# Transformer layer on one core: values in sixteen transfers, two x buffers, GELUs in two groups

## What was changed

The value transfers become sixteen of 32 partitions each (before: four of 128), with plain token order, so that the permuting copy `xnT_v` on ScalarE goes. x has two buffers instead of one and a kept copy, so that `keep_x` on ScalarE goes too. SyncE issues the second shift ahead of the values and of the next x. `hidden` has twelve buffers instead of six. On ScalarE GELUs 0 to 5 stand together, then exponentials 4 to 9, then GELUs 6 to 11, and the second norm stands ahead of the next pair's first exponential. TensorE's order follows.

```diff
--- before.py
+++ after.py
@@ -85,7 +85,7 @@
 WIDTHS = [512, 512, 512, 512, 256]
 NSU = len(SCORE_UNITS)
 NVU = NSU
-HIDS = 6
+HIDS = NCH
 
 
 KEY_SUMS = [(1, (0, 448), (0, 2), 1), (1, (448, 512), (0, 1), 6), (2, (0, 384), (0, 2), 2),
@@ -165,8 +165,7 @@
         bg_col = sb("bg_col", [8, 1])
 
 
-        xs = sb("xs", [P, TT, C])
-        x_keep = sb("x_keep", [P, TT, C])
+        xs = [sb(f"xs{n}", [P, TT, C]) for n in range(2)]
         x_res = sb("x_res", [P, TT, C])
         stats = sb("stats", [P, TT, 6])
         moments = sb("moments", [P, TT, 2])
@@ -175,8 +174,6 @@
         center = sb("center", [P, TT])
         xn = sb("xn", [P, TT, C])
         xnT = sb("xnT", [P, TOK])
-
-        xnT_v = sb("xnT_v", [P, TOK])
         q_parts = sb("q_parts", [P, 3, TOK], BF16)
         k_parts = sb("k_parts", [P, 3, TOK], BF16)
         q_rest = sb("q_rest", [P, TOK])
@@ -245,8 +242,7 @@
         bias_cols = sem("bias_cols")
         w_split = sem("w_split")
 
-        x_loaded = sem("x_loaded")
-        x_kept = sem("x_kept")
+        x_loaded = [sem(f"x_loaded{n}") for n in range(2)]
         x_added = sem("x_added")
         x_stats = sem("x_stats")
         x_moments = sem("x_moments")
@@ -256,7 +252,6 @@
         xn_ready = sem("xn_ready")
         xnT_ps = sem("xnT_ps")
         xnT_ready = sem("xnT_ready")
-        xv_ready = sem("xv_ready")
         q_ps = sem("q_ps")
         k_ps = sem("k_ps")
         v_ps = sem("v_ps")
@@ -312,7 +307,7 @@
         GATE_STEPS = 9
         NSP, NVP, NMP, NKP = 2 * NSU, 2 * NVU, 2 * NMAX, 2 * NKS
 
-        STACK_IN, SHIFT_IN = 16 * (2 * TERMS + 1), 16 * NR
+        STACK_IN, SHIFT_IN, V_IN = 16 * (2 * TERMS + 1), 16 * NR, 16 * G * (P // KB)
         NC_DMA, NWA_DMA, NW_DMA = 1, 2, 9
         x_pairs = x.rearrange("(n s) (t p) c -> n p (s t) c", s=2, p=P)
         out_pairs = out.rearrange("(n s) (t p) c -> n p (s t) c", s=2, p=P)
@@ -337,9 +332,9 @@
         def _(sp):
             def load_x(p):
 
-                reuse(sp, xn_ready, p)
-                reuse(sp, x_kept, p)
-                sp.dma_start(xs[:, :, :], pair_of(x_pairs, p)).then_inc(x_loaded, 16)
+                reuse(sp, xn_ready, p - 1)
+                reuse(sp, x_added, p - 1)
+                sp.dma_start(xs[p % 2][:, :, :], pair_of(x_pairs, p)).then_inc(x_loaded[p % 2], 16)
 
             def row(v):
                 return v.rearrange("(a n) -> a n", a=1)
@@ -384,8 +379,9 @@
 
                 sp.wait_ge(v_ready, p + 1)
                 reuse(sp, pv, NVP * (p - 1))
-                for i in (0, 2, 1, 3):
-                    sp.dma_start(v_diag[p % 2][KB * i:KB * i + KB, :, :, :], v_tok[:, i, :, :]).then_inc(v_in, 16)
+                for q in range(P // KB):
+                    for i in (0, 2, 1, 3):
+                        sp.dma_start(v_diag[p % 2][KB * i:KB * i + KB, q, :, :], v_tok[KB * q:KB * q + KB, i, :, :]).then_inc(v_in, 16)
 
             def shift(p, b):
 
@@ -402,10 +398,11 @@
             def step(p):
                 if p + 1 < PAIRS:
                     front(p + 1)
+                shift(p, 1)
+                if p + 1 < PAIRS:
                     values(p + 1)
                 if p + 2 < PAIRS:
                     load_x(p + 2)
-                shift(p, 1)
                 if p + 1 < PAIRS:
                     shift(p + 1, 0)
                 if p:
@@ -455,9 +452,9 @@
 
             def residual(p):
 
-                pool.wait_ge(x_kept, p + 1)
+                pool.wait_ge(x_loaded[p % 2], 16 * (p // 2 + 1))
                 reuse(pool, x2_ready, p)
-                pool.tensor_tensor(x_res[:, :, :], x_keep[:, :, :], bp[:, None, :].to_broadcast([P, TT, C]), ALU.add).then_inc(x_added, 1)
+                pool.tensor_tensor(x_res[:, :, :], xs[p % 2][:, :, :], bp[:, None, :].to_broadcast([P, TT, C]), ALU.add).then_inc(x_added, 1)
 
             def add_expert(p, e):
 
@@ -532,9 +529,9 @@
                 return last
 
             def front_norm(p):
-                act.wait_ge(x_loaded, 16 * p + 16)
+                act.wait_ge(x_loaded[p % 2], 16 * (p // 2 + 1))
                 reuse(act, xnT_ps, p)
-                normalise(xn, xs, rstd, center, x_center, p).then_inc(xn_ready, 1)
+                normalise(xn, xs[p % 2], rstd, center, x_center, p).then_inc(xn_ready, 1)
 
             def second_norm(p):
                 act.wait_ge(x2_ready, p + 1)
@@ -545,19 +542,6 @@
                 act.wait_ge(xnT_ps, p + 1)
                 reuse(act, v_ps, p)
                 nc.scalar.activation(xnT[:, :], up_ps[0][:, :], ACT.Copy).then_inc(xnT_ready, 1)
-
-            def front_v(p):
-
-                reuse(act, v_ps, p)
-                act.wait_ge(xnT_ready, p + 1)
-                nc.scalar.activation(xnT_v[:, :].rearrange("c (t s q) -> c t q s", t=TT, s=KB),
-                                     xnT[:, :].rearrange("c (t q s) -> c t q s", t=TT, s=KB), ACT.Copy).then_inc(xv_ready, 1)
-
-            def keep_x(p):
-
-                act.wait_ge(x_loaded, 16 * p + 16)
-                reuse(act, x_added, p)
-                nc.scalar.activation(x_keep[:, :, :], xs[:, :, :], ACT.Copy).then_inc(x_kept, 1)
 
             def front_qk(p, n):
 
@@ -626,33 +610,27 @@
                 if more:
                     front_qk(p + 1, 0)
                     front_qk(p + 1, 1)
-                    front_v(p + 1)
                 if prev:
                     weight_rows(f)
-                if more:
-                    keep_x(p + 1)
-                if prev:
-                    for n in range(4):
+                if prev:
+                    for n in range(5):
                         gelu(f, n)
                 max_rows(p, 1)
-                exp(p, 4)
-                exp(p, 5)
-                if prev:
-                    for n in range(4, 8):
+                if prev:
+                    gelu(f, 5)
+                for n in range(4, NSP):
+                    exp(p, n)
+                if prev:
+                    for n in range(6, 9):
                         gelu(f, n)
-                for n in range(6, NSP):
-                    exp(p, n)
-                if prev:
-                    gelu(f, 8)
-                    gelu(f, 9)
                 if more:
                     max_rows(p + 1, 0)
                 if prev:
-                    gelu(f, 10)
-                    gelu(f, 11)
+                    for n in range(9, NCH):
+                        gelu(f, n)
+                second_norm(p)
                 if more:
                     exp(p + 1, 0)
-                second_norm(p)
                 first_half(p)
                 if more:
                     exp(p + 1, 1)
@@ -664,8 +642,6 @@
             front_x(0)
             front_qk(0, 0)
             front_qk(0, 1)
-            front_v(0)
-            keep_x(0)
             act.wait_ge(bias_ps, 2)
             nc.scalar.activation(b1_col[:, :], att[:, 8:8 + NCH], ACT.Copy).then_inc(bias_cols, 1)
             nc.scalar.activation(bg_col[:, :], att[0:8, 32:33], ACT.Copy).then_inc(bias_cols, 1)
@@ -704,8 +680,8 @@
                 last.then_inc(mom_sem, 1)
 
             def front_stats(p):
-                dve.wait_ge(x_loaded, 16 * p + 16)
-                layernorm_stats(xs, stats, x_stats, moments, x_moments, p)
+                dve.wait_ge(x_loaded[p % 2], 16 * (p // 2 + 1))
+                layernorm_stats(xs[p % 2], stats, x_stats, moments, x_moments, p)
 
             def front_qk(p, n):
 
@@ -721,7 +697,7 @@
             def front_v(p):
 
                 dve.wait_ge(v_ps, p + 1)
-                reuse(dve, v_in, 16 * G * p)
+                reuse(dve, v_in, V_IN * p)
                 by_head = v_tok[:, :, :, :].rearrange("p n t c -> p (n t c)")
                 out = bass.AP(tensor=by_head.tensor, offset=by_head.offset, ap=[by_head.ap[0], (TT * C + D, G), (KB, TT * G), (1, D)])
                 nc.vector.tensor_tensor(out, up_ps[1][:, :].rearrange("p (a i d) -> p i a d", i=G, d=D),
@@ -963,9 +939,8 @@
 
             def front_v(p):
                 pe.wait_ge(qk_rest, 2 * p + 1)
-                pe.wait_ge(xv_ready, p + 1)
                 for t in range(TT):
-                    last = mm(up_ps[1][:, t * C:t * C + C], xnT_v[:, t * P:t * P + P], wa[:, 2 * C:3 * C], start=True, stop=True)
+                    last = mm(up_ps[1][:, t * C:t * C + C], xnT[:, t * P:t * P + P], wa[:, 2 * C:3 * C], start=True, stop=True)
                 last.then_inc(v_ps, 1)
 
             def maxima(p, b, lo, hi, banks=(max_ps,)):
@@ -1037,7 +1012,7 @@
                 b, u = divmod(k, NVU)
                 pe.wait_ge(exps, NSP * p + NSU * b + u + 1)
                 if u == 0:
-                    pe.wait_ge(v_in, 16 * G * (p + 1))
+                    pe.wait_ge(v_in, V_IN * (p + 1))
 
                     pe.wait_ge(y_ready, 2 * p + 1) if b else reuse(pe, xl_ready, p)
                 for j, off, gg in SCORE_UNITS[u]:
@@ -1161,59 +1136,57 @@
 
                 maxima(p, 1, 5, NMAX)
                 if prev:
+                    up(f, 4)
```

(77 more changed lines are left out.)

## The program it belongs to

```python
def attn(x, W_attn, b_attn, W_proj, b_proj):          # x: layernorm of the input
    q, k, v = jnp.split(x @ W_attn + b_attn, 3, axis=2)
    ...                                               # to [B, H, T, 8], rotation of q and k
    att = jnp.einsum('bhqd,bhkd->bhqk', q, k) * (1.0 / math.sqrt(hd))
    att = jax.nn.softmax(jnp.where(causal, att, -jnp.inf), axis=-1)
    y = jnp.einsum('bhqk,bhkd->bhqd', att, v)
    return y.transpose(0, 2, 1, 3).reshape(B, T, C) @ W_proj + b_proj

def ffn(x, Wg, bg, W1, b1, W2, b2):                   # x: layernorm of the residual
    topk_w, topk_idx = jax.lax.top_k(jnp.einsum('bsd,de->bse', x, Wg) + bg, 2)
    topk_w = jax.nn.softmax(topk_w, axis=-1)
    combine = jnp.sum(jax.nn.one_hot(topk_idx, 6) * topk_w[..., None], axis=-2)
    h = jax.nn.gelu(jnp.einsum('bsd,edh->ebsh', x, W1) + b1[:, None, None, :], approximate=False)
    y = jnp.einsum('ebsh,ehd->ebsd', h, W2) + b2[:, None, None, :]
    return jnp.einsum('ebsd,bse->bsd', y, combine)

x = x + attn(layernorm(x), ...)
x = x + ffn(layernorm(x), ...)
```

## Baseline

| | before |
|---|---|
| median of 3 runs | 548.11 us (548.05 to 551.67) |
| profiled execution, its own time | 544.45 us |
| profiled execution, span | 542.6 us |
| TensorE busy, share of the span | 408.3 us, 75% |
| VectorE busy | 301.0 us, 55% |
| ScalarE busy | 273.2 us, 50% |
| GpSimd busy | 264.0 us, 49% |
| mean granted TensorE clock | 0.933 of full speed |
| table loads on ScalarE ahead of GELUs / of exponentials | 22 / 20, 1.28 us each |
| period of a step (exponential 5 of two steps, 304.13 and 364.88 us) | 60.75 us |

### Profiler output for the unedited kernel

One profiled execution on the slowest core, in us unless ns is written; L12 is line 12 of the kernel. 1 busy time (PEld: TensorE's weight loads), 2 busy tenths in 40 slices (PEclk: granted clock), 3 DMA queues, 4 the chain that ended last, 5 costly groups with the idle time before them and its releaser, 6 DMA issues.

```text
span 542.6 us, 16367 instructions
## 1 busy us (share of the span) xinstructions
PE 408.3 (75%) x7007; PEld 281.4 (52%) x7007; DVE 301.0 (55%) x688; ACT 273.2 (50%) x377; POOL 264.0 (49%) x285
## 2 busy tenths in 40 slices
PE   2446374978879777979778787878888877788886
PEld 1223242455646556555646555555646555466676
DVE  4457164845757374835766374836666375546422
ACT  2315032837285645737376536737276636356451
POOL 5517163543664285643763285624663476321314
PEclk9999565999899998899999989999889999699989
DMA  7652800190016400280018301380018100000000
GB/s 208 149 76 80 139 3 13 53 165 2 4 31 155 64 2 20 79 153 2 3 31 173 45 4 32 90 129 3 4 31 174 25 2 24 2 4 3 19 2 19
DMA packets 31313, 30.09 MB, mean 55 GB/s; under 512 B 2805, under 2 KB 26888, under 8 KB 31112
## 3 DMA queue, kind: packets, MB, share of 16 engines
q1 hardware_dynamic: 31240, 29.04, 25.9%
HBM read 4.52 MB, written 2.10 MB: 12 GB/s over the span
## 4 chain that ended last, share of the span: by engine, by line
PE 38%; DVE 15%; ACT 15%; issue 9%; POOL 9%; DMA 9%; SPq 5%; POOLq 0%; ACTq 0%; DVEq 0%
PE down L1124 8%; DMA q_stack<-maxT 7%; DVE neg_max L736 6%; POOL p_sum L484 6%; PE up L1112 6%; ACT xn L531 3%; SPq L366 3%; ACT L586 3%; ACT probs L586 3%; PE att L1046 2%; PE max L988 2%; PE max L996 2%; PE att L1063 2%; PE up L958 2%; PE down L1099 2%
## 5 line engine op out<-in xcount | busy, mean ns | idle before, releaser
L484 POOL TENSOR_TENSOR p_sum<-p_sum,probs 128x256 f32<-128x256 f32 (+2 forms) x120 | 107.9, 899 | 87.9 <-ACT probs L586 74.0
L736 DVE TENSOR_REDUCE neg_max<-max 128x4 f32<-128x1024 f32 (+3 forms) x93 | 97.2, 1045 | 48.5 <-PE max L996 48.4
L586 ACT ACTIVATE probs<-score 128x1024 f32<-128x1024 f32 (+1 forms) x80 | 75.1, 939 | 79.7 <-PE score L1029 79.3
L1124 PE MATMUL down<-w_sb,hidden 128*128 128x128 f32 x720 | 97.5, 292 | 3.2 <-ACT hidden L592 3.2
L1124 PEld LDWEIGHTS down<-w_sb,hidden 128*128 128x128 f32 x720 | 90.1, 203 | 12.5 <-ACT hidden L592 8.6
L592 ACT ACTIVATE hidden<-up,b_col 128x512 f32<-128x512 f32 x87 | 58.9, 687 | 58.0 <-PE up L1112 57.6
L469 POOL TENSOR_TENSOR acc<-acc,y_w 128x512 f32<-128x512 f32 x48 | 61.7, 1285 | 54.3 <-DVE y_w L845 54.3
L845 DVE TENSOR_TENSOR y_w<-down,combine 128x512 f32<-128x512 f32 x45 | 30.9, 686 | 79.8 <-PE down L1124 79.8
L484 POOL TENSOR_TENSOR p_sum<-probs 128x896 f32<-128x896 f32 x15 | 31.4, 2095 | 78.9 <-ACT probs L586 78.9
L1046 PE MATMUL att<-probs,v_diag 128*32 128x256 f32 (+7 forms) x1024 | 56.2, 309 | 10.7 <-ACT probs L586 9.6
L1046 PEld LDWEIGHTS att<-probs,v_diag 128*32 128x32 f32 x1024 | 31.0, 112 | 36.1 <-issue 16.5
(11 more groups left out here) (149 smaller groups left out, 649.1 us busy)
## 6 DMA issues: line engine op xcount, KB each, us to landing
v_diag<-v_tok SPq DMA_DIRECT2D x32, 256.0 KB, 6.9
q_stack<-q_parts SPq DMA_DIRECT2D x48, 128.0 KB, 2.4
k_stack<-k_parts SPq DMA_DIRECT2D x48, 128.0 KB, 2.4
xs<-L_attn_x SPq DMA_DIRECT2D x8, 256.0 KB, 7.9
layer_out<-acc SPq DMA_DIRECT2D x8, 256.0 KB, 2.3
q_stack<-q_stack SPq DMA_DIRECT2D x8, 128.0 KB, 2.8
w_f<-L_ffn_W SPq DMA_DIRECT2D x1, 768.0 KB
w_sb<-L_ffn_W SPq DMA_DIRECT2D x1, 768.0 KB
```

The lines of the kernel that those rows point to most:

```text
L484: pool.tensor_tensor(total, sofar, new, ALU.add).then_inc(key_sums, 1)
L586: nc.scalar.activation(probs[:, u, :, 0:WIDTHS[u]], score_ps[:, :, 0:WIDTHS[u]], ACT.Exp, scale=SCALE).then_inc(exps, 1)
L736: nc.vector.tensor_reduce(neg_max[:, b * NQ + qt, :].rearrange("p (r m) -> p r m", r=NR)[:, :, m:m + n], banks[u % len(banks)][:, :, 0:n * ...
L1124: last = mm(banks[e % len(banks)][:, t * C:t * C + C], hidden[:, (e * CH + c) % HIDS, t * P:t * P + P], w2_sb[:, e * CH + c, :], start=(c ...
```

## Expected

No engine fills the 60.8 us step (TensorE busy about 50); a chain of waits bounds it. Gains of 2 plus 3 less 1, about 4 us a step, make 26 in about 6.5 steps, plus 2 in the first: 520 us (502 to 540).

## On the chip

Run time went up by 3.0%.

The changed kernel takes 564.64 us (median of 4 runs, 561.7 to 567.9); the kernel before, timed beside it, 549.89 us. The ratio is 1.0305, with a 95% interval of 1.0252 to 1.0358: slower by 3%. The forecast was 520 us.

A forecast was written before the change was run, and what follows sets the result against it.

The forecast's parts named there:

- the shift: Transfer of the row maxima on SyncE's queue: 5.54 us behind values and x, 1.9 alone; first is worth up to 3.6.
- the exponentials that follow each other: ScalarE, units 5 and 6: starts about 1.7 us apart instead of 6.8, without table loads and GELUs between, some 5 sooner.
- 3 at the end and front: Gain kept per step: 3 us, from the second normalisation (about 2.1) and the dropped permuting copy (about 0.9).
- TensorE's late work: Up matmuls of six late GELUs, about 0.9 us each, after the exponentials, partly hidden under GpSimd's row sums: less 1 us.
- what it took off for x: x, issued behind sixteen values, may hold VectorE up to 4 us; of the queue's and exponentials' gain only 2 kept.
- 2 us had been added: First step: 2 us more gained in its shift, beyond the gain per step.
- The second norm ahead of the exponential: Before the second normalisation a table load of 1.27 us and an issue gap of 0.89 leave the chain: about 2.1.
- The permuting copy: Copy on ScalarE, 1.13 us a step, leaves the chain: worth about 0.9 us.
- VectorE's order holds the maxima behind x, and the reciprocal behind those: In-order VectorE may wait up to 4 us for x before its maxima; the row sums' reciprocal stands behind those.
- The other side: x later than VectorE needs; maxima and GELUs' matmuls pile up behind exponentials; step grows 1.5 us, 558 us; slower 0.07.

## Review

### Why the prediction was wrong

The forecast was 520 us (502 to 540), faster; measured were 564.6 us, 3% slower than before (1.025 to 1.036).

**The main cause** is the late load of x. The change puts it on SyncE's queue behind sixteen value transfers that take 10.5 us or more to issue. With x moved ahead of them, and nothing else touched, the kernel took 524.2 us, 0.957 of before. VectorE's wait for x is 41.4 us in the changed kernel and 3.6 in that one. A step (one pair of sequences; means of steps two to six of eight) is 64.1 us and 57.9: of the 6.2 us between them 5.0 are the wait and 1.1 the stretch behind it, in which TensorE ran at a lower granted clock.

**The step that failed** is the sum of the gains. Per step the prediction counted 8.6 us for the shift (3.6) and for the exponentials that follow each other (5), kept 2 of them because x would come late, added "3 at the end and front", and took off 1 for TensorE's late work: 4 us. Without what it took off for x this is 8.6 + 3 - 1 = 10.6 us. With x on time the whole change gained 2.7 us a step (60.5 to 57.9). Of the 8.6 us 3.9 were left at the moment at which VectorE asks for x. TensorE's late work cost 1.7 instead of 1: GpSimd had the second row sums at 21.2 us after the copy of the maxima, and TensorE, with one `up` more and a `lower` put ahead of their matmul, came 2.6 us after it (0.05 before). And of the 3 at the end and front 0.5 were left, because the second norm was 3.0 us sooner behind the reciprocal but the way from it to the next copy took 25.7 us instead of 23.2.

What was taken off for x, 6.6 us, is near the 6.2 that it cost, but by luck. The wait itself was put at "up to 4 us" and was 4.4 to 6.1 us in steps two to six (8.6 in the first): x was issued 12.9 to 15.2 us after the copy of the maxima (forecast 12.7) and its statistics started at 16.4 to 18.0 (forecast for its landing 14.7), while VectorE asked at 12.0. The slower stretch behind the wait was not in the forecast. So a gain of 2.7 less 6.2 made the step 3.6 us longer (60.5 to 64.1), where the prediction had it 4 us shorter.

Point by point:

- *The shift first is worth up to 3.6 us.* TensorE's wait for it fell from 22.3 to 5.0 us in all. In the new order, with the shift again behind the values, exponential 5 came 0.4 to 1.2 us later in steps two to six: that is what it is worth there. In the first step, for which 2 us had been added, it came 6.3 us later and the step took 6.6 us more. That kernel, which also has four value transfers and the permuting copy, took 533.2 us, 9 more than with x first.
- *Exponentials 5 and 6 start 1.7 us apart instead of 6.8, and the next follow so.* The first half holds: they start 1.6 apart. The second doesn't. With x on time exponential 7 starts 4.3 us after 6, and 8 another 2.9 to 3.0 later, because score 7 now stands on TensorE behind maxima that wait for VectorE, which is at the reciprocal of the first row sums (1.74 us), its product and a reduction. Of 6.2 us won at exponential 6, 2.3 are left at exponential 9 (+17.1 against +19.4 us, means of steps two to six). The prediction took a gap of before for the gap in another order.
- *The second norm ahead of the exponential: about 2.1 us.* The norm does start 3.9 instead of 6.1 us after the residual. But the table load and the exponential now stand ahead of the copy `x_h` that follows the norm (3.9 us from norm to copy instead of 2.4), so about 0.7 us is left.
- *The permuting copy: about 0.9 us.* One takes 1.12 us, but TensorE waited only 4.8 us for all eight, 1.9 of it at the first, and at full granted clock the stage that holds it took 32.9 us with it and 32.6 without. So it was worth some 0.3 us there, less than forecast; the means of that stage differ by 0.2 and by 0.8 us in two pairs of kernels.
- *VectorE's order holds the maxima behind x, and the reciprocal behind those.* Right, with TensorE as the second half of the link: the row sums' matmul stands there behind the maxima, an `up` and a `lower` of the experts. With TensorE's scores 8 and 9 moved ahead of the maxima that wait for x the kernel took 566.1 us: exponential 9 came 6.2 to 7.8 us sooner and the step ended no sooner.
- *The other side, "x lands later still", 558 us, chance 0.07.* This is the side that happened, with 3.6 us a step instead of 1.5 and without the part that it gave the GELUs' matmuls. Against the old time at which VectorE asked (15.9 us after the copy of the maxima) an x that lands at 16.6, as in the step shown above, would cost 0.7 us; against the new time, 11.9, it costs 4.7. The prediction had both effects in view and gave their sum a chance that only the gains above could justify.
- *The GELU groups*, as a rival cause of the loss, are out: the new order with the old four transfers and the old queue order, and two x buffers, took 533.2 us (0.971 of before). The sixteen transfers with the late x in the old order took 546.4 us (0.995, just under no difference).

The issue time is also where a page of the Trainium skill and this case differ in part. The Trainium skill, "DMA: Bandwidth & Descriptors", section "Issuing engines are not separate DMA queues", calls the sequencer's time to start a DMA "usually small relative to the DMA itself". For the value transfers of 256 KB the trace agrees: 0.61 us of issue beside 6.9 to landing. A value transfer of 64 KB lands 2.0 us after its issue, and the issue takes 0.59 us of SyncE, in a row with fifteen others; there the measurement decides. The rule of the same page of the Trainium skill, in "Rules for kernel authors", to issue a DMA early and wait for it late is what moving x first does, and the runs agree: 524.2 against 564.6 us.

### What to carry to other kernels

A load stands behind everything that its queue issues before it; when transfers are split or moved, redo the sum for the loads behind them, against the time at which the consumer asks *after* the change, since a reordering that gains time asks sooner. Where an in-order engine has maxima, reciprocals or other links of the chain behind its wait for a load, the wait is paid in full; here 5.0 us of wait cost 6.2 a step, with the slower stretch behind. Don't start from a sum of upper bounds: first follow the new order to the end of the step, with each instruction behind what now stands ahead of it. Here 10.6 us of such gains, counted one by one, were 2.7 together.

### What the runs showed of the hardware

- The issue of a DMA on SyncE takes about the same for a quarter of the bytes: 0.59 us for 32 partitions (64 KB), 0.61 for 128 (256 KB). Landing takes 2.0 and 6.9 us (medians). x, 256 KB, landed 2.9 us after its issue behind sixteen small transfers (3.1 ahead of them) and 7.9 to 8.5 behind four large ones, so the small ones leave no backlog; the delay moved from the transfer engines to SyncE.
- A wait of VectorE was followed by a slower TensorE: behind a stretch of 5.1 us in which TensorE was busy for 1.0, the granted clock was 0.72 over the 14.2 us from x's statistics to the reciprocal; the same stretch with x on time took 12.6 us at 1.00. In steps two to six it was 0.70 to 0.77 with x late. Such a wait is not the only thing that comes before it: in the kernel with the new order alone one of these stretches was at 0.77 with no wait for x.
